# Attention with expanded key/value heads: the last two units get products of their own, the first FFN row is prepared earlier, and the query projections of the first and last units are placed anew

## What was changed

1. The query projections of units 248 to 251 (`ROUNDS - 1, 2`) are done whole, one in each of the steps 242 to 245; those of 252 to 255 are done in halves in the steps 246 to 253. Before, it was halves in 242 to 249 and whole ones in 250 to 253.
2. In steps 1 and 2 the turn stands between the two halves of that step's query projection.
3. Units 254 and 255 each get an attend of their own (`attend_one`, 256 columns), with splits of their own. The last steps are ordered anew on TensorE: the last projection but one is cut in two parts round the last attend, and the last turn and the turn of the first FFN row come ahead of it.
4. The statistics of FFN rows 0 and 1 are taken in steps 247 and 248 (before: 252 and 256), their factors and the write of row 0 come at step 250, and both square roots at step 249.
5. k and v change places in the buffer, and the first keys are loaded without waiting for the end of the value projections. Some loads of FFN weights and of x wait for earlier events, and the first splits change places.

```diff
@@ -82,17 +82,18 @@
...
                     JOBS[j] = (u,)
-                    WORK[at] = [(j, range(C // 2))]
-                    WORK[at + 1] = [(j, range(C // 2, C))]
-                    DONE[at + 1] = j
+                    WORK[u - 6] = [(j, range(C))]
+                    DONE[u - 6] = j
                 else:
                     WORK[at] = [(j, range(C // 2))]
                     WORK[at + 1] = [(j, range(C // 2, C))]
                     DONE[at + 1] = j
-    for u in range(NU - REP, NU):
-        WORK[u - AHEAD] = [(len(JOBS), range(C))]
-        DONE[u - AHEAD] = len(JOBS)
-        JOBS.append((u,))
+    for h in range(REP):
+        at = NU - 10 + 2 * h
+        WORK[at] = [(len(JOBS), range(C // 2))]
+        WORK[at + 1] = [(len(JOBS), range(C // 2, C))]
+        DONE[at + 1] = len(JOBS)
+        JOBS.append((NU - REP + h,))
     LATE = (0, 1)
     JOB_OF = {u: j for j, units in enumerate(JOBS) for u in units}
     B_ROPES = A_ROPES + len(JOBS)
...
-        k_s = R[:, 3584:4096].rearrange("p (l n) -> p l n", l=2)
-        v_s = R[:, 4096:4608].rearrange("p (k l n) -> p k l n", k=TS, l=2)
+        k_s = R[:, 4096:4608].rearrange("p (l n) -> p l n", l=2)
+        v_s = R[:, 3584:4096].rearrange("p (k l n) -> p k l n", k=TS, l=2)
         pT_s = R[:, 4608:6656].rearrange("p (l k n) -> p l k n", l=2, k=TS)
...
                     load_mask(0)
                     store_values(V2, 0, 1)
+                    sp.wait_ge(k_stored[0], 16 * (NB * K_SLOT0 + 1))
+                    sp.wait_ge(k_stored[1], 16 + 16 * NB * (HKV // 2))
+                    load_keys(0)
                     store_weights(b, D0)
                     sp.wait_ge(dq_step, b * DQ_STEPS + LEAF7 + 1)
                     load_piece(wo_v[1], early_output(1), wo_in[1])
                     store_weights(b, D1)
-                    sp.wait_ge(k_stored[0], 16 * (NB * K_SLOT0 + 1))
-                    sp.wait_ge(k_stored[1], 16 + 16 * NB * (HKV // 2))
-                    sp.wait_ge(wide_mm, A_WIDE)
-                    load_keys(0)
                     sp.wait_ge(dq_step, (b + 1) * DQ_STEPS)
                     load_piece(wo_v[2], early_output(2), wo_in[2])
                     store_values(V3, 1, 1)
...
                     if u == REP:
+                        sp.wait_ge(w_lo, A_PIECES + REP + 2)
+                        sp.wait_ge(w4_tr, 2 * NB)
+                    if u == REP + 2:
                         sp.wait_ge(w_lo, A_PIECES + EARLY)
-                        sp.wait_ge(w4_tr, 2 * NB)
                     load_rows(0, u - REP)
                 if u + 5 in ROW_AT:
...
                 elif c == REP:
                     sp.wait_ge(pT_tr, 2 + NU)
-                elif c == REP + 1:
-                    sp.wait_ge(o_mm, 1 + NU // 2)
                 elif c == REP + 2:
+                    sp.wait_ge(wide_mm, B_WIDE - BURST + 1)
+                elif c == REP + 3:
                     sp.wait_ge(wide_mm, B_WIDE)
                 w4_src = w_scr.rearrange("p j (l c) n -> j c p l n", l=2)
...
 
-            def project(u):
+            def attend_one(u):
+
+                half_of = slice(u % 2 * S, (u % 2 + 1) * S)
+                pe.wait_ge(pT_lo, 1 + u + 1)
+                pe.wait_ge(o_lo, 2 + u - NU // 2)
+                for k in range(TS):
+                    for i, (a, m) in enumerate(PASSES):
+                        last = pe.matmul(o_ps[:, half_of], v_s[:, k, a, :], pT_s[:, m, k, half_of],
+                                         start=k == 0 and i == 0, stop=k == TS - 1 and i == 2)
+                last.then_inc(o_mm, 1)
+
...
+            def project(u, parts=range(BURST)):
 
                 b, h = u // REP, u % REP
                 if u // REP % HB == 0:
                     pe.wait_ge(w_lo, A_PIECES + READY["wo", u // UNITS, h])
                 if u == 0:
                     pe.wait_ge(stage_lo, STAGED // 2 + NB * STAGED)
-                pe.wait_ge(o_lo, 1 + u // 2 + 1)
-                for part in range(BURST):
+                pe.wait_ge(o_lo, 1 + u // 2 + 1 + (1 if u == NU - 1 else 0))
...
-            for u in range(NU + LAG):
-                if u < NU:
-                    scores(u)
+            for u in range(NU):
+                scores(u)
                 if u - 1 in SIDE:
                     pe.wait_ge(x_lo, 2 * SIDE[u - 1][0] + SIDE[u - 1][1] + 1)
-                if AHEAD <= u < NU:
+                if u > AHEAD:
                     turn(u - 1)
                 for j, chunks in WORK.get(u, ()):
-                    query(j, chunks)
-                if u == 1:
-                    turn(u - 1)
+                    if 1 <= u <= AHEAD:
+                        query(j, chunks[:C // 2])
+                        turn(u - 1)
+                        query(j, chunks[C // 2:])
+                    else:
+                        query(j, chunks)
                 if u in SIDE:
                     turn_side(*SIDE[u], u)
                 if u >= LAG:
                     project(u - LAG)
-                if u == NU:
-                    turn(u - 1)
-                    turn_rows(0)
-                if 2 <= u <= NU and u % 2 == 0:
+                if u >= 2 and u % 2 == 0:
                     attend(u - 2)
+            attend_one(NU - 2)
+            project(NU - 3)
+            turn(NU - 1)
+            turn_rows(0)
+            project(NU - 2, range(BURST // 2))
+            attend_one(NU - 1)
+            project(NU - 2, range(BURST // 2, BURST))
+            project(NU - 1)
 
 
             for f in range(NT):
...
             query_high(0)
+            query_swap(1)
             output_weights_hi(1)
-            query_swap(1)
 
 
             def exponent(u):
...
-            for u in range(NU + LAG):
+            def output_one_high(u):
+                half_of = slice(u % 2 * S, (u % 2 + 1) * S)
+                act.wait_ge(o_mm, 2 + u - NU // 2 + 1)
+                act.activation(o_s[:, HI, half_of], o_ps[:, half_of], ACT.Copy).then_inc(o_hi, 1)
+
+            for u in range(NU):
                 if u - 1 in LATE:
                     query_swap(DONE[u - 1])
                 if u >= LAG and u % 2:
                     output_high(u - LAG)
+                if u == AHEAD:
+                    turned_high(u - 1)
+                if u - 1 in DONE:
+                    query_high(DONE[u - 1])
                 if u < AHEAD:
                     exponent(u)
-                if u - 1 in DONE:
-                    query_high(DONE[u - 1])
-                if 1 <= u <= NU:
+                if u >= 1 and u != AHEAD:
                     turned_high(u - 1)
-                if AHEAD <= u < NU:
+                if u >= AHEAD:
                     exponent(u)
                 if u in DONE and u not in LATE:
                     query_swap(DONE[u])
                 if u in SIDE:
                     act.wait_ge(w_lo, A_PIECES + PIECE_AT[u // UNITS * UNITS + REP] + 1)
                     x_high(*SIDE[u], pT_ps)
-                if u in (1, 2):
-                    output_weights_hi(u + 1)
-                if u == NU - 4:
+                if u in (2, 3):
+                    output_weights_hi(u)
+                if u == NU - 7:
                     row_std(0)
-                if u == NU:
-                    row_high(0)
                     row_std(1)
                 if u in PIECE:
                     kind, _, h = PIECE[u]
...
 
+            output_one_high(NU - 2)
+            turned_high(NU - 1)
+            row_high(0)
+            output_one_high(NU - 1)
+
 
             for f in range(NT):
...
                 dve.tensor_scalar(ln_row[:, :].rearrange("p (c j) -> p c j", c=C),
                                   acc[:, f % HT, :].rearrange("p (j c) -> p c j", c=C), ln_mv[:, s, 0:1],
                                   ln_r[:, col], ALU.subtract, ALU.mult).then_inc(ln_rows, 1)
+
+            def rows(f):
+                row_factor(f)
+                row_write(f)
 
             def row_low(f):
...
 
+            def output_one_low(u):
+                half_of = slice(u % 2 * S, (u % 2 + 1) * S)
+                dve.wait_ge(o_hi, 1 + u - NU // 2 + 1)
+                dve.tensor_tensor(o_s[:, LO, half_of], o_ps[:, half_of], o_s[:, HI, half_of].bitcast(F32),
+                                  ALU.subtract).then_inc(o_lo, 1)
+
             def add_projection(b):
...
 
-            for u in range(NU + LAG):
-                if u < NU:
+            for u in range(NU):
+                if u < AHEAD:
+                    query_cos(DONE[u - 1])
+                if u < NU - 1:
                     add_mask(u)
                 if u >= LAG and u % 2:
                     output_low(u - LAG)
-                if u == 0 or u - 1 in LATE:
+                if u == AHEAD:
                     query_cos(DONE[u - 1])
+                if u <= AHEAD:
                     query_add(DONE[u - 1])
-                if AHEAD <= u <= NU:
+                if u >= AHEAD:
                     turned_low(u - 1)
                 if u - 1 in DONE:
```

(37 more changed lines are left out.)

## The program it belongs to

```python
# x, ctx: (8, 256, 1024); mask (8, 256, 256); 32 query heads, 8 key/value heads of width 128
q = rope((layernorm(x) @ wq)); k = rope(ctx @ wk); v = ctx @ wv      # k, v repeated 4 times
attn = softmax(q @ k.T / sqrt(128) + mask)
x = x + (attn @ v) @ wo
# FFN: 4-bit codes looked up in a table give a dense (1024, 1024) weight
e = norm(layernorm(x)); y = where(e > 64, ln(x) @ w_high.T, ln(x) @ w_low.T) + bias
out = x + y
```

## Where the time went without the edit

| what | value |
|---|---|
| median of 3 runs | 2477.3 us (2476.72 to 2478.38) |
| the profiled execution | 2475.24 us, span 2473.5 us |
| TensorE busy | 2451.5 us, 99% of the span, 13152 matmuls |
| VectorE, ScalarE, GpSimd busy | 61%, 46%, 18% |
| granted TensorE clock | 1.0 in the mean over the span |
| TensorE in the chain that ended last | 95% of the span |

### One profiled run, no edit

The page is one execution under the profiler, slowest core; times in us unless marked ns, Lnnn a source line. Parts: engine busy times, 40 slices in busy tenths (PEclk is TensorE's granted clock), DMA queues, the critical chain, the costliest instruction groups (busy, mean ns, idle before and its releaser), DMA issues.

```text
span 2473.5 us, 36211 instructions
## 1 busy us (share of the span) xinstructions
PE 2451.5 (99%) x13152; PEld 2117.4 (86%) x13152; DVE 1504.4 (61%) x3581; ACT 1141.2 (46%) x2498; POOL 454.4 (18%) x682
## 2 busy tenths in 40 slices
PE   8999999999999999999999999999999999999999
PEld 7998998988888888888888888888888888887887
DVE  7787776555556565555555555565555655655554
ACT  5555545454545455555554444444444444443110
POOL 1000001222222222222222222222222222222111
PEclk9999999999999999999999999999999999999999
DMA  7466567222122222212245412212111112114211
GB/s 248 157 207 196 179 216 261 86 72 89 62 86 69 77 81 73 86 69 77 73 150 183 145 60 70 67 60 69 64 60 60 60 65 73 60 56 145 98 68 52
DMA packets 178464, 255.39 MB, mean 103 GB/s; under 512 B 15600, under 2 KB 114160, under 8 KB 178288
## 3 DMA queue, kind: packets, MB, share of 16 engines
q1 hardware_dynamic: 178288, 253.08, 31.2%
HBM read 181.73 MB, written 71.30 MB: 102 GB/s over the span
## 4 chain that ended last, share of the span: by engine, by line
PE 95%; DVE 2%; DMA 1%; ACT 1%; issue 1%; POOL 0%; SPq 0%; ACTq 0%; DVEq 0%
PE bank L742 28%; PE bank L808 28%; PE bank L758 7%; PE bank L846 7%; PE bank L791 7%; PE bank L681 6%; PE bank L704 6%; PE bank L779 4%; PE bank L653 1%; PE bank L642 0%; DMA raw<-in_L_xattn_wo 0%; DMA residual<-in_ctx 0%; PE bank L662 0%; PE bank L769 0%; DMA small_split<-k_scratch 0%
## 5 line engine op out<-in xcount | busy, mean ns | idle before, releaser
L742 PE MATMUL bank<-acts_split,weights_split 128*128 128x512 f32 (+1 forms) x3360 | 769.6, 379 | 0.0
L808 PE MATMUL bank<-weights_split,small_split 128*128 128x512 f32 x3072 | 740.9, 390 | 6.5 <-DVE small_split L1613 6.5
L808 PEld LDWEIGHTS bank<-weights_split,small_split 128*128 128x128 f32 x3072 | 573.9, 188 | 125.6 <-DVE small_split L1613 5.7
L742 PEld LDWEIGHTS bank<-acts_split,weights_split 128*128 128x128 f32 x3360 | 576.7, 189 | 97.6
L1721 POOL TENSOR_SCALAR probs<-probs,row_numbers 128x256 f32<-128x256 f32 x512 | 240.5, 482 | 1328.4 <-DVE row_numbers L1603 1328.4
L1592 DVE CUSTOM_DVE_ANT_0 probs<-bank,mask_tile 128x256 f32<-128x256 f32 x512 | 197.1, 421 | 256.2 <-PE bank L758 243.6
L1128 ACT ACTIVATE probs<-probs,row_numbers 128x256 f32<-128x256 f32 x512 | 256.6, 502 | 50.5 <-DVE row_numbers L1598 46.4
L1144 ACT ACTIVATE small_split<-bank 128x512 fp32r<-128x512 f32 x128 | 76.5, 597 | 398.0 <-PE bank L791 397.9
L1714 POOL TENSOR_TENSOR rope_x<-rope_x,sin_t 128x512 f32<-128x512 f32 (+1 forms) x140 | 168.4, 1203 | 490.3 <-ACT rope_x L1111 489.7
L1564 DVE SCALAR_TENSOR_TENSOR rope_a<-bank,cos_t 128x512 f32<-128x512 f32 (+1 forms) x140 | 90.3, 645 | 274.2 <-ACT rope_x L1111 274.2
L758 PEld LDWEIGHTS bank<-small_split 128*128 128x128 f32 x1536 | 217.7, 190 | 21.0 <-DVE small_split L1575 0.8
(11 more groups left out here) (110 smaller groups left out, 2369.7 us busy)
## 6 DMA issues: line engine op xcount, KB each, us to landing
raw<-in_L_xattn_wq SPq DMA_DIRECT2D x61, 512.0 KB, 4.4
raw<-in_L_xattn_wo SPq DMA_DIRECT2D x60, 512.0 KB, 3.5
k_scratch<-small_split SPq DMA_DIRECT2D x64, 256.0 KB, 2.2
v_scratch<-small_split SPq DMA_DIRECT2D x32, 512.0 KB, 3.0
x_scratch<-raw SPq DMA_DIRECT2D x64, 256.0 KB, 2.8
acts_split<-x_scratch SPq DMA_DIRECT2D x32, 512.0 KB, 6.4
mask_tile<-in_mask_BxSxS_ff SPq DMA_DIRECT2D x64, 256.0 KB, 3.6
small_split<-k_scratch SPq DMA_DIRECT2D x64, 256.0 KB, 2.6
```

The lines of the kernel that those rows point to most:

```text
L742: last = pe.matmul(query_bank(j)[:, 0:wide], wq_s[:, h, c, a, :], xT[:, c, m, b * S:b * S + wide], start=c == 0 and i == 0, stop=c == C - ...
L808: last = pe.matmul(out_ps[part][:, :], o_s[:, a, u % 2 * S + t * P:u % 2 * S + (t + 1) * P], wo_s[:, h, m, n * BANK:(n + 1) * BANK], start ...
```

## Measured

The edit hardly moved the run time (-0.37%).

The kernel after took 2468.89 us (median of 7 runs, 2467.22 to 2470.72) beside 2477.58 us of the kernel before (7 runs, 2476.67 to 2479.97): 0.9963 of it, with an interval of 0.9951 to 0.9974. The profiled execution took 2468.72 us; its span is 2466.9 us.

What follows compares the result with a forecast made beforehand. The prediction took TensorE, busy for 99% of the span, to bound the kernel. From 2477.3 us it took 8.1 us of idle time at stage B's ends and added 2 us of new gaps: 2471.2 us, range 2468.0 to 2475.0 us.

Steps and rivals of the forecast that it cites:

- All that can be won is idle time: Whole kernel: TensorE is busy for 99% of the span and loses no columns, so only gaps between its instructions can shrink.
- Nothing was left to do while the last products were split: End of stage B: reason given for four TensorE gaps, together 7.1 us, with 3.31 us before the last two projections.
- The 1.75 us ahead of the doubled projection: End of stage B: a TensorE gap of 1.75 us, expected to nearly close with projections behind each attend and turn.
- The 1.46 us in the steps with half query projections: End of stage B: a 1.46 us gap before a projection, which whole queries in steps 242 to 245 should cover.
- Two microseconds of new gaps by the row work: Around step 250: row work beside the residual additions makes VectorE late to the next maximum and split, costing 2 us.
- The strongest way to the other side: Steps 246 to 253: half queries cover the softmax chain too little, odd steps gap about 1 us; about 2479 us.
- The start: Start of stage B: turns inside the query and earlier keys win about 1 us of 1.8 us of gaps.
- The sum: Whole kernel: 2477.3 us less 8.1 us of closed gaps plus 2 us of new ones gives 2471.2 us.
- the clock as full throughout: Whole kernel: TensorE was taken to run at full granted clock throughout; no size was given for it.

## Afterwards

### Why the prediction held, and where its reasons were off

**The main cause: idle time of TensorE at the two ends of the attention stage (stage B).** TensorE was busy for 2451.5 us before and after, while the span fell from 2473.5 to 2466.9 us. In the last steps the gaps fell from 7.12 us in four to 2.17 us in two; at the start they fell from 2.37 us to 0.51 us. In a variant with the row work three steps later the start alone was put back: the gaps there rose from 0.50 to 3.28 us and the time from 2465.85 to 2469.94 us, of which 0.9 us was in the traces an earlier stage that took longer. The forecast was 2471.2 us, with a range of 2468.0 to 2475.0 us; 2468.89 us lies in it, 2.3 us under the forecast.

**All that can be won is idle time: right.** TensorE was busy for 2451.5 us in both kernels, VectorE for 1504.4 and 1505.7 us, ScalarE for 1141.2 and 1141.8 us.

**"Nothing was left to do while the last products were split": right in size, half wrong in cause.** The 3.31 us ahead of the last two output projections of the stage were put down to the split of one joined product, to be closed by own products. With the joined product (attend) put back and the early work on the FFN rows kept, only 1.41 us returned, with the 0.60 us ahead of the last attend. The other 1.9 us was ScalarE: it loaded the table of the square root and waited for VectorE's statistics of FFN row 1, with the copy of the last product behind them in its program order. With own products and the row work late, 1.58 us and 0.48 us of gaps stood in the tail. So the own products give 2.0 us, and moving the row work out of the tail 1.9 us; neither does it alone. The prediction booked the move of the row work as a cost of 2 us only and its gain under the own products. That its sum held all the same is luck in this term: the change happened to hold both. The Trainium skill, page "ScalarE: Activation LUTs", section "What ACT_TABLE_LOAD costs", gives about 1283 ns for the load, and the trace agrees: 1.28 us. The same section of the Trainium skill gives about 2.66 us for a whole switch, with a drain. In the trace of the kernel after the exponent followed 1.30 us after the load began (2230.76 to 2232.06 us), so here page and measurement differ and the measurement decides. In the kernel before the load ended at 2272.41 + 1.28 = 2273.69 us, 0.15 us after the last attend; what kept the copy back was the 1.68 us of waiting for the statistics behind it.

**The 1.75 us ahead of the doubled projection (two output projections in a row) was to close by a projection behind each attend and turn; it was VectorE's order and its row work.** VectorE did the last unit's mask and maximum first, 0.88 us, and only then the split that TensorE waited for. With that order alone put back the gap rose from 0.26 to 1.34 us. With the row work alone put back it rose to 0.90 us. With the joined attend and the doubled projection put back it stayed at 0.27 us.

**The 1.46 us in the steps with half query projections, to be covered by whole ones: right.** Whole queries cover the step in which VectorE also splits a weight piece for 1.23 us; with the queries put back the gap returned as 1.59 us.

**Two microseconds of new gaps by the row work: right, at 1.91 us.** VectorE does 2.9 us of it between the residual additions and the next mask and split. With the row work moved on by three steps this gap was gone; one of 0.46 us came, and one of 0.26 us grew to 0.88 us. The strongest way to the other side, gaps of about 1 us in each odd step because half queries do not cover the softmax chain, did not come: the kernel after has 0.26 us beside the row work's gap.

**The start was undersized: about 1 us forecast, 1.85 us measured.** The prediction counted two gaps, 0.52 and 1.28 us, and took about 1 us of these 1.8 us as won. Both closed, and a third of 0.23 us as well; 0.17 us was new. Of the two means that it named, the turns inside the query projection and the earlier load of the keys, the load shows no gain in the traced pair: the gap ahead of the first scores was 0.34 us before and after.

**The sum and the rest.** The gaps' account is 4.95 us (end) + 1.86 us (start) = 6.8 us, where the prediction had 6.1 us; stage B is 7.15 us shorter. The medians differ by 8.7 us, so 1.9 us of the measured gain is not in the gaps' account, and that the time came out 2.3 us under the forecast is mostly this. A part may be a term that the prediction lacked, since it took the clock as full throughout: the granted clock. In two profiled runs of variants that keep the gap of 1.9 us (one with the joined attend put back, one with VectorE's old order), the clock stood at half behind that gap, and 12 matmuls took 4.61 and 4.60 us for 3.06 us, 1.55 us lost. The mean clock of the span, listed for each run, was under 1.000 in 22 of 24 runs of the kernel before, in 5 of 7 of the kernel after, in 9 of 14 of the two variants with the same 1.9 us gap, and in none of 20 runs of the four variants whose longest gap in these steps was 1.6 us. The profiled execution of the kernel before has 1.000, and at 2475.24 us it is 2.3 us under that kernel's median: its trace shows a run without the loss. The three runs of the kernel before at 1.000 (2475.24, 2475.47 and 2476.18 us) and the two of the kernel after (2467.22 and 2468.72 us) are 7.7 us apart in their means, so by these few runs the clock is worth about 1 us of the 8.7 us. No trace here shows where the clock of the kernel before falls in its other runs. Stage A, the projections of keys and values, ended anywhere from 387.0 to 389.6 us in eight traces of kernels that are nearly alike in it, and in the traced pair it was 0.6 us longer after. So it can move a time by more than the rest of the difference; whether it does so between the medians is not shown.

### What to carry to other kernels

When the busiest engine stands at 99%, list its gaps one by one and name for each the instruction that ended it and what stood ahead of that one on its own engine: here about 3 of 7.1 us at the end was work of no urgency placed ahead of the copy or split that TensorE waited for (a square root 1.9 us, a mask 0.9 to 1.1 us). The Trainium skill, page "Perfetto Trace Analysis", section "Optimization Strategy", asks for the same: find the gaps of the engine that is optimized for and what blocks each. In the runs here the answer stood one step further back, in what the blocker's own engine did ahead of it. Side work moved out of a tail lands on another step, so put it where its engine is not already loaded by something else: three steps further on it added 1.1 us of gaps (0.46 + 0.88 - 0.26) instead of 1.91 us, and all four runs list a mean clock of 1.000.

### What the runs showed of the hardware

- A gap of TensorE of 1.9 us, after more than 1,800 us without one, was followed in two traces by matmuls at a granted clock of 0.50, which is 1.2 GHz for 2.4 GHz, at a cost of 1.55 us; in the trace of the kernel after, the same gap of 1.91 us was not followed by it. Over its seven runs that kernel lists 1.000 twice and 0.999 five times; that the five all lost the clock at this gap is not shown. That 1.2 and 2.4 GHz are the two levels is also what the Trainium skill states, page "TensorE: Matmul & The Clock Gate", section "What's actually happening", and the trace agrees with 1.00 and 0.50.
- Two executions of the same steady stretch can differ in pace by about 0.04%: from the start of stage B to its step 239 the kernel after took 1764.4 us, and two variants with the same steps there 1765.1 us. So differences under 1 us are read from single gaps and not from the span.
